# Attention's output projection: the bias added by a one-row product on TensorE in place of an add on VectorE

## The chip, the cores and the metric

One core of one Trainium2 chip. The metric is the device time of one execution in microseconds (us); a time of the kernel is the median of several runs.

## The reference

A language-model tower of two layers over 32 sequences of 256 tokens, 8192 tokens of 128 channels. The change lies in the attention of the second layer:

```python
h = h + _L1_attn_ref(_layernorm(h, axis=-1), w_qkv, b_qkv, w_dconv, w_proj, b_proj)

# in _L1_attn_ref, with 8 heads of 16 channels
qkv = x @ w_qkv + b_qkv
...
q = _l2norm(q)
k = _l2norm(k)
...
attn = jnp.einsum('nhld,nhle->nhde', k, v)
out = 0.5 * v + INV_PI * jnp.einsum('nhld,nhde->nhle', q, attn)
out = _l2norm(out)
out = out + dconv_v
out = out.transpose(0, 2, 1, 3).reshape(n, l, H * D)
out = out @ w_proj + b_proj
```

The last line is what matters: 128 channels are projected to 128, and the same 128 biases `b_proj` are added to every token. The result is then added to `h`. All of it is in f32.

## The kernel before

The kernel is a chain of stages; all engines meet at a barrier between two of them. The stage of the change is `attention_block`. Behind it comes `top2_experts`, which reads the table that this stage fills.

`attention_block` takes the tokens in 8 units of 1024, each as 8 tiles of 128 tokens by 128 channels. Every engine has a program of its own, written out in full, and the engines meet by semaphores. Each program is 11 calls of its `step(a, b, c, e)` with `step(n, n - 1, n - 2, n - 3)`: in one step unit a is loaded and normalized, unit b gets its queries, keys, values and the key-value product, unit c its outputs and the projection, and unit e the second norm and the router's logits. The order inside a step is fixed by hand, and each engine runs its instructions in that order.

What the change touches, with its neighbours:

- VectorE, `residual` (L1808): adds the shared experts' part to the loaded rows `h3`, which stay in SBUF until the unit is done.
- VectorE, `add_bias` (L1824): once ScalarE has read `h3` for the first norm (semaphore `xn`), adds the bias `bp`, which lies in all 128 partitions, to the whole unit, 128 partitions by 1024 elements. It stands near the end of the step, between `route` and `attention`.
- VectorE, `unit_keys` (L1854): scales the keys and signals `kn`. TensorE's `attention` (L2081) waits for it and forms the key-value products of the unit, signal `at`. VectorE's `attention` (L1859) waits for `at` and masks them.
- TensorE, `project` (L2122): waits for ScalarE's copy of the transposed outputs `cT`, then one product for each of the 8 tiles into PSUM banks 6 and 7, signal `pr`. Behind it in the step come the q transposes, the logits (L2140), half of the convolution's heads (L2106 to L2108), the key-value product (L2081) and the transposes of the next unit's input (L2038).
- VectorE, `projected` (L1892): waits for `pr` and adds banks 6 and 7 to `h3`.
- VectorE, `q_and_k` (L1830): waits for the q and k products (L2059) and adds their bias.
- VectorE, `choose` and `placed`: in the steps in which a group of two units, or later of one, ends, the router's choice and the places of the tokens in the table; the last of it writes into `rows` (L1997).
- POOL, `scatter` (L1784): for each group, when its rows are ready, two indirect DMAs for each tile. The groups are units 0 and 1, 2 and 3, 4 and 5, 6, 7.

An f32 product shows in the trace as two matmul records, each with its weight load.

Of the kernel before, what the change touches and what calls it, by code (L numbers as in the profile page):

```python
# [8 lines left out]
ALU = mybir.AluOpType  # L9
# [4 lines left out]
C = 128  # L14
# [5 lines left out]
UT = UNIT // P  # L20
# [41 lines left out]
def bc(ap, at, n):  # L62

    pat = [list(x) for x in ap.ap]
    pat.insert(at, [0, n])
    return bass.AP(tensor=ap.tensor, offset=ap.offset, ap=pat)
# [1490 lines left out]
def attention_block(nc, k, aw, band, shared, ybuf, table, ybuf2):  # L1557
# [4 lines left out]
    with Stage(nc, "att") as s:  # L1562
        wq, bq, wp, bp, wr, br = (aw[n] for n in ("wq", "bq", "wp", "bp", "wr", "br"))
        eps = s.sb("eps", [P, 1])
        mask = s.sb("mask", [P, P])
        h3 = s.sb("h3", [P, 4, UT, C])
# [10 lines left out]
        cT = s.sb("cT", [P, UNIT])  # L1577
# [22 lines left out]
        ps = s.pb("ps", [P, 8, 512])  # L1600
# [3 lines left out]
        S = {n: s.sem(n) for n in names}  # L1604
# [8 lines left out]
        there = lambda n: 0 <= n < NU  # L1613
# [6 lines left out]
        def group_ending(n):  # L1620

            for g, units in enumerate(GROUPS):
                if units[-1] == n:
                    return g
            return None
# [167 lines left out]
        def _(dve):  # L1793
# [11 lines left out]
            def residual(n):  # L1805
                if there(n):
                    dve.wait_ge(s_ld[n % 4], 16 * (n // 4 + 1))
                    dve.tensor_tensor(h3[:, n % 4, :, :], h3[:, n % 4, :, :], shared[:, n * UT:(n + 1) * UT, :], ALU.add)  # L1808
                    dve.drain()
                    norm_stats(h3[:, n % 4, :, :], bs1, ba1[:, n % 2, :, :], S["bn"])  # L1810

            def factors(n, ready, ba, rb, nb, done):
                if there(n):
                    dve.wait_ge(ready, n + 1)
                    dve.reciprocal(rb[:, n % 2, :], rb[:, n % 2, :])
                    dve.drain()
                    dve.scalar_tensor_tensor(nb[:, n % 2, :], ba[:, n % 2, :, 0], -1.0, rb[:, n % 2, :], ALU.mult,
                                             ALU.mult).then_inc(done, 1)

            def add_bias(n):  # L1820
                if there(n):

                    dve.wait_ge(S["xn"], n + 1)
                    dve.tensor_tensor(h3[:, n % 4, :, :], h3[:, n % 4, :, :], bc(bp[:, :], 1, UT), ALU.add)  # L1824

            def q_and_k(n, half):
                if there(n):
                    ts = slice(half * 4, half * 4 + 4)
                    dve.wait_ge(S["QK"], 2 * n + half + 1)
                    dve.tensor_tensor(qk[:, ts, :], bank(2).rearrange("p (t n) -> p t n", n=2 * C),  # L1830
                                      bc(bq[:, 0:2 * C], 1, 4), ALU.add).then_inc(S["qk"], 1)

            def values(n):
                if there(n):
                    dve.wait_ge(S["V"], n + 1)
                    if n >= 2:
                        dve.wait_ge(S["dc"], n - 1)
                    dve.tensor_tensor(v[:, n % 2, :, :], bank(2).rearrange("p (t n) -> p t n", n=C),
                                      bc(bq[:, 2 * C:3 * C], 1, UT), ALU.add).then_inc(S["v"], 1)

            def sums(n):
                if there(n):
                    dve.wait_ge(S["sq"], n + 1)
                    dve.tensor_reduce(rr[:, n % 2, :, :].rearrange("p t h -> p (t h)"), heads(sq[:, :, :]), AX,
                                      ALU.add).then_inc(S["ssq"], 1)

            def unit_keys(n):
                if there(n):
                    dve.wait_ge(S["rt"], n + 1)
                    dve.reciprocal(rr[:, n % 2, :, :], rr[:, n % 2, :, :])  # L1850
                    dve.drain()
                    kk = by_head(qk[:, :, C:2 * C])
                    dve.wait_ge(S["sq"], n + 1)
                    dve.tensor_tensor(kk, kk, bc(rr[:, n % 2, :, NH:2 * NH], 3, HD), ALU.mult).then_inc(S["kn"], 1)  # L1854
# [7 lines left out]
            def outputs(n):  # L1862
                if there(n):
                    dve.wait_ge(S["o"], n + 1)
                    dve.tensor_tensor(by_head(on[:, :, :]), bank(6).rearrange("p (t h e) -> p t h e", e=HD, h=NH),
                                      bc(rr[:, n % 2, :, 0:NH], 3, HD), ALU.mult)
                    dve.drain()
                    dve.scalar_tensor_tensor(on[:, :, :], v[:, n % 2, :, :], 0.5, on[:, :, :], ALU.mult,
                                             ALU.add).then_inc(S["o2"], 1)

            def out_sums(n):
                if there(n):
                    dve.wait_ge(S["osq"], n + 1)
                    dve.tensor_reduce(ro[:, :, :], by_head(osq[:, :, :]), AX, ALU.add).then_inc(S["oss"], 1)

            def unit_outputs(n):
                if there(n):
                    dve.wait_ge(S["ro"], n + 1)
                    dve.reciprocal(ro[:, :, :], ro[:, :, :])
                    dve.drain()  # L1880
                    oo = heads(on[:, :, :])
                    dve.tensor_tensor(oo, oo, bc(ro[:, :, :].rearrange("p t h -> p (t h)"), 2, HD), ALU.mult)
                    dve.drain()
                    dve.wait_ge(S["dc"], n + 1)
                    oo = by_head(on[:, :, :])
                    dve.tensor_tensor(oo, oo, bank(4).rearrange("p (h t e) -> p t h e", e=HD, h=NH), ALU.add)\
                        .then_inc(S["on"], 1)

            def projected(n):
                if there(n):  # L1890
                    dve.wait_ge(S["pr"], n + 1)
                    dve.tensor_tensor(flat(h3[:, n % 4, :, :]), bank(6), flat(h3[:, n % 4, :, :]), ALU.add)\  # L1892
                        .then_inc(S["h4"], 1)
                    dve.drain()

            def stats2(n):
                if there(n):
                    norm_stats(h3[:, n % 4, :, :], bs2, ba2[:, n % 2, :, :], S["bn2"])

            def logits(n):  # L1900
                if there(n):
                    first = 0 if len(GROUPS[-1]) == 1 and n >= NU - 2 else (n % 2) * UT
                    dve.wait_ge(S["lg"], n + 1)
                    dve.tensor_tensor(lg[:, first:first + UT, :], ps[:, 0, 0:UT * E1].rearrange("p (t e) -> p t e", e=E1),
                                      bc(br[:, :], 1, UT), ALU.add).then_inc(S["lgc"], 1)
                    dve.drain()
# [5 lines left out]
            def route(g):  # L1912
                if g is None:
                    return
                w = tiles_of(g)
                mine = slice(0, w)
                dve.tensor_reduce(f[:, mine], lg[:, mine, :], AX, ALU.max)
                dve.drain()
                dve.tensor_tensor(pr[:, mine, :], lg[:, mine, :], bc(f[:, mine], 2, E1), ALU.subtract)\
                    .then_inc(s_sub, 1)  # L1920
# [85 lines left out]
            def step(a, b, c, e):  # L2006
                stats2(e)
                q_and_k(b, 0)
                outputs(c)
                factors(e, S["sd2"], ba2, rb2, nb2, S["rb2"])  # L2010
                placed(group_ending(e - 1))
                out_sums(c)
                q_and_k(b, 1)
                unit_outputs(c)
                residual(a)
                values(b)
                factors(a, S["sd"], ba1, rb1, nb1, S["rb"])
                sums(b)
                projected(c)
                unit_keys(b)  # L2020
                logits(e)
                route(group_ending(e))
                add_bias(b)
                attention(b)
                choose(group_ending(e))

            for n in range(LAST):
                step(n, n - 1, n - 2, n - 3)
# [3 lines left out]
        def _(pe):  # L2032
            tile = lambda n, t: ps[:, n + t // 4, (t % 4) * P:(t % 4 + 1) * P]
            cols = lambda ap, t: ap[:, t * P:(t + 1) * P]
# [83 lines left out]
            def project(n):  # L2118
                if there(n):
                    pe.wait_ge(S["cT"], n + 1)  # L2120
                    for t in range(UT):
                        last = pe.matmul(tile(6, t), cols(cT[:, :], t), wp[:, :], start=True, stop=True)  # L2122
                    last.then_inc(S["pr"], 1)

            def transpose_norm(n):
# [304 lines left out]
```

## Time and profile before

| | |
|---|---|
| median of 3 runs | 1942.25 us (1939.56 to 1944.21) |
| the profiled execution | 1946.61 us, its span 1944.9 us |
| TensorE matmul (PE), busy in the span | 1429.9 us (74%) |
| TensorE weight load (PEld) | 1040.0 us (53%) |
| VectorE (DVE) | 1117.6 us (57%) |
| POOL | 1035.3 us (53%) |
| ScalarE (ACT) | 767.4 us (39%) |
| first and last start of L1824 | 1263.9 and 1479.9 us |

Busy times are of the one profiled execution; the span runs from its first to its last instruction. In a timeline, a bracket at the end of a row gives how long the engine had stood idle and which instruction released it. Records of the same kind that follow each other are merged into one row, with their count behind the x.

### The profile page before, as it was taken

The numbers are of one execution on the slowest core, as the hardware profiler recorded it, in microseconds if no ns is written. First come the engines' busy times: TensorE is split into PE (matmuls) and PEld (weight loads), VectorE is DVE, ScalarE is ACT, GpSimd is POOL, SyncE is SP. The second block draws the span as 40 slices with busy tenths as digits, with TensorE's granted clock in tenths as the row PEclk, the third lists the DMA queues.
The fourth block names the chain that finished last, engine by engine and source line by source line (L and its number), as shares of the span: only waits on it lengthen the run. The fifth ranks groups of instructions, "written<-read, shape, count | busy, mean of one in ns | idle before, by whom it ended". The sixth has DMA issues, their size and how long they took to land. (4 is left out here: it accounts for less than half of the span.)

```text
span 1944.9 us, 23959 instructions
## 1 busy us (share of the span) xinstructions
PE 1429.9 (74%) x7660; PEld 1040.0 (53%) x7660; DVE 1117.6 (57%) x2402; ACT 767.4 (39%) x1454; POOL 1035.3 (53%) x764
## 2 busy tenths in 40 slices
PE   2369999999956766658559988378775229999991
PEld 2247667666642434335436665277765207776671
DVE  3368888888816568579843333378897403333331
ACT  0036666666644542322333332235443213433330
POOL 6638888888851001100026887100544746877775
PEclk9669999999987878769769999599988559999996
DMA  8895000000000110120024554201121225555545
GB/s 70 49 159 100 0 0 0 0 0 0 0 1 0 44 44 13 39 57 1 0 66 84 93 89 66 49 11 44 62 61 42 67 74 84 84 80 85 88 61 111
DMA packets 171880, 96.23 MB, mean 49 GB/s; under 512 B 40162, under 2 KB 164323, under 8 KB 171747
## 3 DMA queue, kind: packets, MB, share of 16 engines
q0 software_dynamic: 40448, 32.60, 14.5%
q1 hardware_dynamic: 131362, 62.76, 14.1%
q8 instruction: 36, 0.59, 0.1%
q14 instruction: 34, 0.27, 0.0%
HBM read 46.02 MB, written 53.49 MB: 51 GB/s over the span
## 5 line engine op out<-in xcount | busy, mean ns | idle before, releaser
L340 DVE SCALAR_TENSOR_TENSOR cnx_y<-top_hT,tok_cw,cnx_y 128x1012 f32<-128x1012 f32 (+2 forms) x192 | 282.6, 1472 | 31.9 <-issue 24.1
L2267 POOL DMA_INDIRECT ybuf<-mo_yo,mo_ids x160 | 249.0, 1556 | 95.7 <-issue 48.3
L1784 POOL DMA_INDIRECT table<-att_rows,att_sloti x128 | 128.6, 1005 | 223.4 <-DVE att_rows L1997 185.6
L2281 ACT ACTIVATE mo_hs<-mo_psh,mo_b 128x512 f32<-128x512 f32 x160 | 109.9, 687 | 187.2 <-PE mo_psh L2333 187.2
L1414 POOL DMA_INDIRECT moe_xg<-xrows,top_idx x64 | 62.3, 973 | 178.5 <-POOLq L42 155.3
L2333 PE MATMUL mo_psh<-mo_xT,mo_w 128*128 128x512 f32 x320 | 146.9, 602 | 8.9 <-DVE mo_gw L2290 5.7
L2344 PE MATMUL mo_pso<-mo_w,mo_hs 128*128 128x128 f32 x1280 | 149.6, 275 | 1.4 <-DVE mo_yo L2301 1.4
L2344 PEld LDWEIGHTS mo_pso<-mo_w,mo_hs 128*128 128x128 f32 x1280 | 146.2, 192 | 2.1 <-DVE mo_yo L2301 1.6
L2297 DVE TENSOR_TENSOR mo_yo<-mo_pso,mo_b 128x512 f32<-128x512 f32 x40 | 27.7, 692 | 181.3 <-DMA ybuf<-mo_yo,mo_ids 151.0
L467 PE MATMUL cnx_pswide<-cnx_yn,cnx_w1c 128*128 128x512 f32 x256 | 124.1, 607 | 2.9 <-ACT cnx_gl L399 2.0
L434 POOL TENSOR_TENSOR cnx_w2s<-tok_w,cnx_gs 128x512 f32<-128x512 f32 x64 | 106.1, 1677 | 28.6 <-DVE cnx_gs L359 28.6
L474 PE MATMUL cnx_psout<-cnx_gl,cnx_w2s 128*128 128x256 f32 x512 | 117.4, 383 | 4.5 <-POOL cnx_w2s L434 4.5
L1424 POOL DMA_INDIRECT ybuf<-moe_yo,top_idx x64 | 101.5, 1586 | 35.4 <-issue 21.9
L474 PEld LDWEIGHTS cnx_psout<-cnx_gl,cnx_w2s 128*128 128x128 f32 x512 | 98.3, 192 | 31.5 <-issue 11.0
L381 ACT ACTIVATE cnx_junk<-cnx_gl 128x256 bf16<-128x256 f32 x256 | 103.3, 404 | 5.3
L861 POOL TENSOR_TENSOR lru_uu<-lru_ta,lru_tb 128x1024 f32<-128x1024 f32 x8 | 18.8, 2346 | 159.5 <-DVE lru_tb L917 159.5
L1447 ACT ACTIVATE moe_hs<-moe_psh,moe_b 128x512 f32<-128x512 f32 x64 | 44.0, 687 | 145.5 <-PE moe_psh L1510 145.5
L376 ACT ACTIVATE cnx_y<-top_hT,tok_cb,tok_cw 128x1024 f32 (+1 forms) x33 | 40.8, 1240 | 140.6 <-DVE cnx_yn L367 78.7
L2333 PEld LDWEIGHTS mo_psh<-mo_xT,mo_w 128*128 128x128 f32 x320 | 58.5, 193 | 69.3 <-issue 60.3
L442 POOL TENSOR_TENSOR cnx_rs<-cnx_rs,top_nhalf 128x8 f32<-128x8 f32 x32 | 84.8, 2649 | 5.0 <-issue 4.5
L452 POOL TENSOR_TENSOR cnx_g<-cnx_ss,top_half 128x8 f32<-128x8 f32 x32 | 74.4, 2326 | 20.1 <-ACT cnx_junk L381 20.1
L459 POOL TENSOR_TENSOR top_hT<-top_hT,cnx_out 128x1024 f32 (+1 forms) x32 | 75.2, 2349 | 7.0 <-ACT cnx_out L416 6.7
(407 smaller groups left out, 3271.1 us busy)
## 6 DMA issues: line engine op xcount, KB each, us to landing
table<-cnx_empty SPq DMA_DIRECT2D x8, 1370.0 KB, 23.6
mo_xg<-table SPq DMA_DIRECT2D x40, 274.0 KB, 3.1
moe_w<-L_ffn_w_dram SPq DMA_DIRECT2D x32, 256.0 KB, 3.1
ybuf<-lru_ho SPq DMA_DIRECT2D x8, 512.0 KB, 3.9
xrows<-lru_tb SPq DMA_DIRECT2D x8, 512.0 KB, 4.0
att_h<-ybuf SPq DMA_DIRECT2D x8, 512.0 KB, 4.9
ybuf<-att_h SPq DMA_DIRECT2D x8, 512.0 KB, 3.2
mo_w<-L_ffn_W_dram SPq DMA_DIRECT2D x16, 256.0 KB, 3.2
```

The costliest lines, as they stand in the source:

```text
L340: last = dve.scalar_tensor_tensor(dst[:, :, a:b], src[:, :, a + o:b + o], w["cw"][:, i.l, t:t + 1], dst[:, :, a:b], ALU.mult, ALU.add)
L381: last = act.activation(junk[:, h, b, :], gl[:, i.v, h, b * SEQ:(b + 1) * SEQ], ACT.Square, accum_out=ss[:, i.v, h, b:b + 1])
L434: last = pool.tensor_tensor(w2s[:, i.v, h, :, :], bc(w["w2"][:, i.l, h, :], 1, UB), bc(gs[:, i.v, h, :], 2, C), ALU.mult)
L442: pool.tensor_tensor(rs[:, i.v, :], rs[:, i.v, :], k["nhalf"][:, 0:UT], ALU.pow)\
L467: last = pe.matmul(ps_wide[:, c * 512:(c + 1) * 512], w1c[:, h * C:(h + 1) * C], yn[:, i.v, c * 512:(c + 1) * 512], start=True, stop=True)
L474: last = pe.matmul(ps_out[:, b * SEQ:(b + 1) * SEQ], w2s[:, i.v, h, b, :], gl[:, i.v, h, b * SEQ:(b + 1) * SEQ], start=(h == 0), stop=(h = ...
L1424: pool.indirect_dma_start(ybuf, bass.IndirectOffsetOnAxis(ap=idx[:, i, t:t + 1], axis=0), yo[:, i % 2, t, :], None, compute_op=ALU.add).th ...
L1784: pool.indirect_dma_start(table, bass.IndirectOffsetOnAxis(ap=sloti[:, m % 2, q, t:t + 1], axis=0), rows_out[:, m % 2, t, :], None).then_i ...
L2267: pool.indirect_dma_start(ybuf2, bass.IndirectOffsetOnAxis(ap=ids[:, i, t:t + 1], axis=0), yo[:, p.u, t, :], None, compute_op=ALU.add).the ...
L2281: act.activation(hs[:, p.u, m, :], psh[:, m, :], ACT.Gelu, bias=b1[:, p.e, m:m + 1])\
L2333: pe.matmul(psh[:, m, :], w1[:, p.e, m * P:(m + 1) * P], xT[:, p.u, :], start=True, stop=True).then_inc(s_hid[m], 1)
L2344: last = pe.matmul(pso[:, p.u, t * P:(t + 1) * P], hs[:, p.u, m, t * P:(t + 1) * P], w2[:, p.e, m, :], start=(m == 0), stop=(m == HT - 1))
```

## The change

In `project` each half of the unit (4 tiles, one PSUM bank of 512 columns) begins with a product whose stationary operand is one row of 128 ones and whose moving operand is the first row of `bp`, read four times over: it puts the bias into all 128 rows of the bank and starts the accumulation. The tiles' products then add to it. `add_bias` on VectorE goes, with its wait.

```diff
--- before.py
+++ after.py
@@ -1817,12 +1817,6 @@
                     dve.scalar_tensor_tensor(nb[:, n % 2, :], ba[:, n % 2, :, 0], -1.0, rb[:, n % 2, :], ALU.mult,
                                              ALU.mult).then_inc(done, 1)
 
-            def add_bias(n):
-                if there(n):
-
-                    dve.wait_ge(S["xn"], n + 1)
-                    dve.tensor_tensor(h3[:, n % 4, :, :], h3[:, n % 4, :, :], bc(bp[:, :], 1, UT), ALU.add)
-
             def q_and_k(n, half):
                 if there(n):
                     ts = slice(half * 4, half * 4 + 4)
@@ -2020,7 +2014,6 @@
                 unit_keys(b)
                 logits(e)
                 route(group_ending(e))
-                add_bias(b)
                 attention(b)
                 choose(group_ending(e))
 
@@ -2118,8 +2111,11 @@
             def project(n):
                 if there(n):
                     pe.wait_ge(S["cT"], n + 1)
-                    for t in range(UT):
-                        last = pe.matmul(tile(6, t), cols(cT[:, :], t), wp[:, :], start=True, stop=True)
+                    for c in range(2):
+                        pe.matmul(ps[:, 6 + c, :].rearrange("p (t n) -> p t n", n=C), k["ones"][0:1, :],
+                                  bc(bp[0:1, :], 1, 4), start=True, stop=False)
+                        for t in range(4 * c, 4 * c + 4):
+                            last = pe.matmul(tile(6, t), cols(cT[:, :], t), wp[:, :], start=False, stop=t % 4 == 3)
                     last.then_inc(S["pr"], 1)
 
             def transpose_norm(n):
```

## Rows read from the trace of the kernel before

**Rows 1.** Attention stage by windows: length, then PE, PEld, DVE, ACT, POOL busy us.

```profile
1228.00:1583.00 355.00, 208.40 (x1428) 190.90 (x1428) 240.45 (x639) 127.43 (x223) 130.89 (x144) 0.79 0.16 49
```

**Rows 2.** Timeline of VectorE, step 5: start, duration, engine, line, tiles, idle before.

```profile
1384.96 1.21 DVE L1892 TENSOR_TENSOR att_h<-att_ps,att_h 128x1024 f32<-128x1024 f32 x1
...
1387.28 1.23 DVE L1854 TENSOR_TENSOR att_qk<-att_qk,att_rr 128x1024 f32<-128x1024 f32 x1
...
1388.74 1.22 DVE L1824 TENSOR_TENSOR att_h<-att_h,top_bp 128x1024 f32<-128x1024 f32 x1
...
1390.65 0.69 DVE L1859 TENSOR_TENSOR att_am<-att_ps,att_mask 128x512 f32<-128x512 f32 x1 [0.69 <-PE att_ps L2081]
```

**Rows 3.** Timeline of TensorE, from step 5 into step 6.

```profile
1374.75 3.78 PE L2067 MATMUL att_ps<-top_wq,att_xT 128*128 128x128 f32 x16 [6.42 <-DVE att_qk L1830]
...
1381.22 2.05 PE L2122 MATMUL att_ps<-top_wp,att_cT 128*128 128x128 f32 x16 [0.24 <-ACT att_cT L1700]
...
1383.11 1.04 PE L2038 MATMUL att_ps<-top_ident,att_qk 128*128 128x128 f32 x8
...
1388.56 2.05 PE L2081 MATMUL att_ps<-att_v,att_qk 128*128 128x128 f32 x16
...
1392.60 1.99 PE L2059 MATMUL att_ps<-top_wq,att_xT 128*128 128x256 f32 x8 [1.11 <-ACT att_xT L1668]
```

**Rows 4.** Instructions of L1824, and what L1859 waits for (us in all, times).

```profile
L1824 DVE TENSOR_TENSOR att_h<-att_h,top_bp x8: 1217/1220/1227, 1263.9 to 1479.9; 128x1024 f32<-128x1024 f32 x8
...
  PE att_ps L2081: 7.9, 6
```

**Rows 5.** Timeline of TensorE: steps 2, 2, 2, 3, 3, 4, 6, 7.

```profile
1287.27 1.09 PE L2038 MATMUL att_ps<-top_ident,att_qk 128*128 128x128 f32 x8 [0.42 <-DVE att_v L1838]
...
1293.29 2.70 PE L2081 MATMUL att_ps<-att_v,att_qk 128*128 128x128 f32 x16 [2.30 <-DVE att_qk L1854]
...
1295.79 1.92 PE L2038 MATMUL att_ps<-top_ident,att_xa 128*128 128x128 f32 x8
...
1316.60 1.09 PE L2038 MATMUL att_ps<-top_ident,att_qk 128*128 128x128 f32 x8 [0.60 <-DVE att_v L1838]
...
1322.62 2.05 PE L2081 MATMUL att_ps<-att_v,att_qk 128*128 128x128 f32 x16 [0.52 <-DVE att_qk L1854]
...
1350.29 2.05 PE L2081 MATMUL att_ps<-att_v,att_qk 128*128 128x128 f32 x16 [0.51 <-DVE att_qk L1854]
...
1416.29 2.05 PE L2081 MATMUL att_ps<-att_v,att_qk 128*128 128x128 f32 x16 [0.58 <-DVE att_qk L1854]
...
1454.27 2.05 PE L2081 MATMUL att_ps<-att_v,att_qk 128*128 128x128 f32 x16 [0.41 <-DVE att_qk L1854]
```

**Rows 6.** Timeline of VectorE: step 4 and step 8.

```profile
1352.38 0.69 DVE L1859 TENSOR_TENSOR att_am<-att_ps,att_mask 128x512 f32<-128x512 f32 x1
...
1475.53 1.23 DVE L1892 TENSOR_TENSOR att_h<-att_ps,att_h 128x1024 f32<-128x1024 f32 x1 [1.03 <-PE att_ps L2122]
```

**Rows 7.** Timeline of VectorE and POOL at the end of the stage.

```profile
1501.72 0.96 POOL L1784 DMA_INDIRECT table<-att_rows,att_sloti  x1 [19.77 <-DVE att_rows L1997]
...
1528.06 0.22 DVE L1997 TENSOR_TENSOR att_rows<-att_hot 128x64 f32<-128x64 f32 x1
...
1581.64 0.96 POOL L1784 DMA_INDIRECT table<-att_rows,att_sloti  x1 [0.30 <-issue]
```

**Rows 8.** Instructions of L1031 and L2122: ns min/median/max, first and last start, shape.

```profile
L1031 PE MATMUL lru_ps<-rec_wout,lru_o x128: 275/275/378, 636.2 to 824.3; 65*128 65x128 f32 x128
...
L2122 PEld LDWEIGHTS att_ps<-top_wp,att_cT x128: 186/192/297, 1284.8 to 1511.1; 128*128 128x128 f32 x128
...
L2122 PE MATMUL att_ps<-top_wp,att_cT x128: 274/275/377, 1284.8 to 1511.2; 128*128 128x128 f32 x128
```

**Rows 9.** Timeline of TensorE in the second mixture of experts.

```profile
1608.97 3.60 PE L2333 MATMUL mo_psh<-mo_xT,mo_w 128*128 128x512 f32 x8
...
1612.41 0.60 PE L2322 MATMUL mo_psx<-top_ident,mo_xg 128*128 128x128 f32 x4
```

## The prediction

> **What bounds the kernel now.** I read the page first. Over the whole span TensorE is busier than VectorE, so the page alone doesn't say whom the change helps: it takes work from the one and gives it to the other. Both edits lie in the attention stage, from 1228 to 1583 us. There the view by windows has VectorE busy 240 us of 355 and TensorE 208 [rows 1]. Neither is full, so I went on to the timeline, step by step of the hand-written order. I number a step by n; it has unit b = n - 1 at `attention` and `add_bias` and unit c = n - 2 at `project`. `add_bias` thus runs in steps 1 to 8, `project` in steps 2 to 9.
>
> The reader is to see four things. First, in step 5 VectorE ends the scaling of the keys (L1854) at 1387.28 + 1.23 = 1388.51 [rows 2]; TensorE starts the key-value product (L2081) at 1388.56, and that takes 2.05 us [rows 3]. VectorE fills the meantime with a small evacuation and the added bias (L1824), and then stands still 0.69 us before L1859, because the product isn't there yet [rows 2]. That wait occurs in 6 of 8 steps, 7.9 us in all [rows 4]. In the other two, steps 4 and 6, `route` comes on top and both arrive together: in step 4 the product ends at 1350.29 + 2.05 = 1352.34 [rows 5] and L1859 starts at 1352.38 [rows 6]; step 6 repeats this.
>
> Second, between `project` and the key-value product TensorE has a chain of its own: q transposes, logits, four heads of the convolution. In step 5 it runs from 1381.22 to 1388.56 with no idle time noted [rows 3].
>
> Third, once the product ends, the next step hangs on it: TensorE's input transposes, ScalarE's copy, the q and k product, and VectorE's L1830, which waits for that. A late L1859 is a late step. The steps with a `choose` give VectorE a queue of its own behind L1859, but that starts when L1859 does.
>
> Fourth, the end of the stage is POOL's. Released by the routed rows of group 2 it starts its scatters at 1501.72 and starts the 64th at 1581.64, one in (1581.64 - 1501.72) / 63 = 1.27 us, with nothing but its own issue between them [rows 7]. So what is late up to step 8 moves the end of the kernel. What is late in step 9 is covered: the rows of group 3 are written at 1528.3 [rows 7], and POOL, with 32 scatters of group 2 before it, comes to them at 1501.72 + 32 x 1.27 = 1542.
>
> **What the change removes.** Eight adds of 1.22 us, 9.8 us of VectorE [rows 4]. I cost them at nothing. What covers each is the key-value product, which ends after the add in six steps and within 0.1 us of it in the other two. Without the add VectorE reaches L1859 earlier and waits longer for the same product, whose start depends on L1854, ahead of the add. If that cover were gone, a step would gain at most 1.22 us. The other edge, the wait for `xn`, goes too; it never ends last in the trace.
>
> **What it adds.** Per unit two products of one row by 512 columns, in front of each half of the projection and behind the wait for `cT`. An f32 product shows as two passes. No matmul in the trace has one partition. The nearest in that is L1031 with 65: a pass of 128 columns has a median of 275 ns, just as the full-height ones of the projection L2122 [rows 8], so I count nothing for the missing partitions. The nearest in columns is L2333: eight passes of 512 columns, started at 1608.97, with the next group on TensorE at 1612.41, are 3.44 us or 0.43 a pass [rows 9]. Two products are four passes: 4 x 0.43 = 1.72 us a unit. From below I take passes of 128 columns, 2.05 / 16 = 0.13 us each in the projection [rows 3], so 0.51 us a unit. From above, at the lower clock level 16 passes of 128 columns take 3.78 us (L2067) against 2.05 (L2122) [rows 3], nearly twice; I count twice, 3.44 us. I take 1.72: the columns match exactly, and the projection beside it runs at the higher level.
>
> Each pass has a weight load, 192 ns by the median [rows 8]. It is hidden by the pass before it: the projection's passes follow each other every 0.13 us [rows 3], less than one load. The Trainium skill, TensorE: Matmul & The Clock Gate, section Part 3 (Packing small matmuls), says a weight load overlaps running matmuls only where its row group differs; by that the four loads would stand open. This trace disagrees: loads of full height, which share their row groups with the running pass, would make a pass of the projection 0.19 us at least, and it takes 0.13.
>
> **Where 1.72 us becomes late.** The stall on TensorE is 1.72 less the idle time it has between `project` and the key-value product:
> - step 2 (c = 0): 0.42 before the q transposes and 2.30 before the product [rows 5], 2.72 in all: nothing late.
> - step 3: 0.60 + 0.52 = 1.12 [rows 5]: 0.60 late.
> - step 4: 0.42, as in step 2, + 0.51 = 0.93 [rows 5]: 0.79 late. VectorE was level with the product, so the lateness passes on whole; the missing add doesn't help, as VectorE only waits.
> - step 5: no idle time [rows 3]: 1.72 late.
> - step 6: 0.42, the same again, + 0.58 = 1.00 [rows 5]: 0.72 late.
> - step 7: 0.41 [rows 5]: 1.31 late.
> - step 8: here VectorE itself waits for the projection, 1.03 us before L1892 [rows 6]: 1.72 late.
> - step 9: 1.72 late, covered by POOL.
>
> Sum: 0.60 + 0.79 + 1.72 + 0.72 + 1.31 + 1.72 = 6.86 us. In steps 2 to 7 `projected` (L1892) itself isn't held: in step 5, the tightest, the projection would end at 1381.22 + 2.05 + 1.72 = 1384.99 and L1892 starts at 1384.96 [rows 2, 3].
>
> **The clock in step 2.** There TensorE stands idle 2.30 us, and the product then takes 2.70 us instead of 2.05, the eight input transposes 1.92 instead of 1.04 as those of q in step 5 [rows 3, 5]: the lower of its two levels for a moment. The bias passes fill 1.72 of the 2.72 us, leaving 1.00, and an idle time of 1.11 us behind step 5's product is followed by q and k passes at the higher level, 1.99 us [rows 3]. So I expect this dip to go, which shortens the chain to L1830 by 0.65 + 0.88 = 1.53 us. Bounds 0 and 1.53; I take 1.53, as the idle time left is nearer to 1.11 than to 2.30. Total: 6.86 - 1.53 = +5.3 us.
>
> The profiled execution took 1946.6 us (span 1944.9 and 1.7 around it), so it would take 1951.9. It lies 4.4 us above the median of the runs, 1942.25; the difference added to the median gives **1947.6 us**, 0.27% slower.
>
> **Rivals.**
> - No gain in step 2: +6.9, 1949.1 us. For it: one execution shows one such dip, and what brings it on isn't seen.
> - The bias passes cost more, loads open or the clock low. Four open loads of 0.19 us [rows 8] make it 1.72 + 0.76 = 2.48 us a unit; then the steps lose 1.36, 1.55, 2.48, 1.48, 2.07 and 2.48, less 1.53: +9.9, 1952.1 us. All at half clock, without that gain, would be six times 1.72 more and 0.72 in step 2: +17.9, 1960 us. For it: no load of one partition is in the trace. Against: the pace of the passes in the projection and in L2333 [rows 3, 9]. The rule on row groups cited above would bring this about.
> - Absorbed. If a pass is as cheap as 0.13 us, only steps 5, 7 and 8 are late, by 0.51, 0.10 and 0.51, less 1.53: -0.4, 1941.8 us. Or the clock holds through steps 5 and 7, whose value products (L2067) run at the lower one, 3.78 us against 2.05 [rows 3], which gives 1.73 us of slack in each and takes their 3.03 off: +2.3, 1944.5 us. Against the latter: 6.42 us of idle time precede that product [rows 3], and no bias pass falls there.
> - Faster: VectorE, not the product, sets the step. Place: L1859. Price: 8 x 1.22 = 9.8 us, so 1932.5 us. It decides as soon as the key-value product is done before VectorE would begin the add. For it: VectorE is the busier in this stage [rows 1]. Against: the wait at L1859 [rows 2, 4]. The Trainium skill, Perfetto Trace Analysis, section Identifying the Most-Contended Engine, would send one here: it names the engine with the highest occupancy as the one to relieve first. Here the trace doesn't bear it out: the idle time stands right behind the add.
>
> **Chances.** Forecast 0.42 (own range 1945 to 1950.5), no gain in step 2 0.20, dearer passes 0.10, absorbed 0.19, faster 0.09. A change under 0.2% (3.9 us) is about what a measurement of this kernel can't tell from none; the runs shown spread over 4.65 us. The forecast lies 1.4 us above that bound, so a third of it counts as no change. Slower: 0.28 + 0.17 + 0.10 = 0.55; no change: 0.14 + 0.03 + 0.18 = 0.35; faster: 0.09 + 0.01 = 0.10. From 1940.5 (the cheap passes and a microsecond for the spread) to 1952.5 (the open loads) the range leaves out the faster case, most of the half-clock one, and little else.
>
> **What would show it.** The four new passes at about 0.43 us between `cT` and the projection; the wait at L1859 growing from 7.9 us to about 22 (9.8 for the adds, 5.1 for the lateness of steps 3 to 7, less 0.65 in step 2); the first scatter of group 2 some 5 us later, counted from the start of the stage; POOL's 80 us behind it unchanged; in step 2 a product of 2.05 us. I am wrong if L1859 starts right behind L1904 without waiting, if the passes take as little as 0.13 us, or if POOL waits again after group 2.

## The result and the profile after

The changed kernel takes 1958.78 us (median of 6 runs) against 1943.23 for the kernel before, measured with it: 15.5 us or 0.80% slower by the medians; the ratio worked out from all runs is 1.0089, with a 95% interval of 1.0061 to 1.0118. The ratios below are of that kind. The direction was the one forecast; the size is three times the 5.3 us forecast, and lies outside the range. The profiled execution took 1958.64 us, with a span of 1956.9.

Lines below L1820 have numbers smaller by 6 or 7 in the changed file, and by 4 behind the projection: L1859 is now L1853, L1892 is L1886, L1854 is L1848, L2081 is L2074. The bias product is L2115, the projection L2118.

First the attention stage by windows, with the columns of [rows 1]. The work has moved as meant: TensorE (the first busy time) is up from 208 to 229 us, VectorE (the third) down from 240 to 232. The window is 12 us longer, but about 2 us of that lie behind POOL's last scatter: its 64th starts 1591.78 - 1581.64 = 10.1 us later (below, and [rows 7]).

```profile
1228.00:1595.00 367.00, 229.42 (x1460) 198.16 (x1460) 231.61 (x631) 127.86 (x223) 128.60 (x146) 0.78 0.16 48
```

The waits of VectorE in front of the masking, the counterpart of [rows 4] (us in all, times, longest): 7.9 us have become 23.3, in all eight steps. What VectorE no longer adds, it stands still for, and more.

```profile
DVE att_am L1853 <- PE att_ps L2074: 23.3, 8, 5.0
```

TensorE's timeline in step 2 (first five rows), step 5 (the next five) and step 7 (the last two), to be read against [rows 3, 5].

```profile
1281.87 2.07 PE L2115 MATMUL att_ps<-top_bp,top_ones 1*128 1x512 f32 x2 [1.11 <-ACT att_cT L1700]
1283.87 2.08 PE L2118 MATMUL att_ps<-top_wp,att_cT 128*128 128x128 f32 x8
1285.88 2.07 PE L2115 MATMUL att_ps<-top_bp,top_ones 1*128 1x512 f32 x2
1287.88 2.08 PE L2118 MATMUL att_ps<-top_wp,att_cT 128*128 128x128 f32 x8
1289.74 1.91 PE L2031 MATMUL att_ps<-top_ident,att_qk 128*128 128x128 f32 x8
...
1382.15 1.12 PE L2115 MATMUL att_ps<-top_bp,top_ones 1*128 1x512 f32 x2 [0.24 <-ACT att_cT L1700]
1383.20 1.16 PE L2118 MATMUL att_ps<-top_wp,att_cT 128*128 128x128 f32 x8
1384.29 1.12 PE L2115 MATMUL att_ps<-top_bp,top_ones 1*128 1x512 f32 x2
1385.34 1.16 PE L2118 MATMUL att_ps<-top_wp,att_cT 128*128 128x128 f32 x8
1386.34 1.04 PE L2031 MATMUL att_ps<-top_ident,att_qk 128*128 128x128 f32 x8
...
1459.73 0.74 PE L2099 MATMUL att_ps<-att_v,top_band 128*128 128x128 f32 x2
1461.01 2.84 PE L2074 MATMUL att_ps<-att_v,att_qk 128*128 128x128 f32 x16
```

From the first bias pass to the q transposes a unit takes 1386.34 - 1382.15 = 4.19 us in step 5, where the projection alone took 1383.11 - 1381.22 = 1.89 [rows 3]: the bias costs 2.30 us, not 1.72. Five more of the eight units take the same 4.18 or 4.19. In step 2 it is 1289.74 - 1281.87 = 7.87, and in step 9, up to the logits, 7.87 as well: nearly every pass takes about twice as long, and the granted clock is 0.50 in both stretches, the lower of TensorE's two levels. In step 7 the level falls further on, in the convolution (two passes in 0.74 us, otherwise 0.39 or 0.44) and the key-value product (2.84 instead of 2.05).

VectorE in step 5 shows what follows: L1886 now waits 0.62 us for the projection, and the masking 3.42 us for the key-value product, against no wait and 0.69 us before [rows 2].

```profile
1386.54 1.22 DVE L1886 TENSOR_TENSOR att_h<-att_ps,att_h 128x1024 f32<-128x1024 f32 x1 [0.62 <-PE att_ps L2118]
...
1393.66 0.69 DVE L1853 TENSOR_TENSOR att_am<-att_ps,att_mask 128x512 f32<-128x512 f32 x1 [3.42 <-PE att_ps L2074]
```

POOL's first and 64th scatter of group 2: 1591.78 - 1511.70 = 80.08 us, against 79.92 in [rows 7]. Behind the stage the chain stands as it did.

```profile
1511.70 0.96 POOL L1784 DMA_INDIRECT table<-att_rows,att_sloti  x1 [28.41 <-DVE att_rows L1991]
...
1591.78 0.96 POOL L1784 DMA_INDIRECT table<-att_rows,att_sloti  x1 [0.30 <-issue]
```

To place the 15.5 us I cut the stage into its steps: a step's length runs from the start of one masking to the start of the next (step 1 from the stage's first residual add; the last column from the masking of step 8 to POOL's first scatter of group 2). "Before, again" is a second profile of the kernel before, "changed, again" one of the changed kernel (both among the experiments below, as are the last three kernels).

| us | 1 | 2 | 3 | 4 | 5 | 6 | 7 | 8 | to scatter | sum |
|---|---|---|---|---|---|---|---|---|---|---|
| before | 36.19 | 28.32 | 28.67 | 27.67 | 38.27 | 27.73 | 37.98 | 26.30 | 19.06 | 270.2 |
| before, again | 32.42 | 27.65 | 27.84 | 27.66 | 38.25 | 27.72 | 37.97 | 26.30 | 19.05 | 264.9 |
| changed | 32.43 | 31.63 | 28.60 | 28.59 | 40.05 | 28.59 | 41.63 | 28.60 | 19.22 | 279.3 |
| changed, again | 36.18 | 30.05 | 31.87 | 28.60 | 38.93 | 31.84 | 39.50 | 31.87 | 19.22 | 288.1 |
| no bias | 32.60 | 27.66 | 27.80 | 27.67 | 37.91 | 30.19 | 38.21 | 26.30 | 19.23 | 267.6 |
| full height | 32.64 | 28.26 | 28.02 | 28.01 | 40.09 | 28.01 | 40.32 | 28.01 | 19.23 | 272.6 |
| padded | 34.39 | 27.66 | 28.00 | 29.65 | 38.97 | 29.64 | 40.57 | 28.01 | 19.23 | 276.1 |

The two profiles of the kernel before differ by 5.3 us in the first three steps alone, so the changed one is set against the undisturbed second: it loses 0.01, 3.98, 0.76, 0.93, 1.80, 0.87, 3.66, 2.30 in steps 1 to 8 and 0.17 behind them, 14.5 us. That is nearly the whole difference of the medians. The second changed one loses 23.2 us, but 3.8 of them in step 1, before the first bias product runs.

### The profile page after: what moved, and what is told of

Same layout as the page of the kernel before. It is cut to its first block and busy times, and to the rows that moved or that the text cites. A ratio compares the mean times of both kernels' runs of the same rounds, so it can differ in the third digit from the quotient of the medians.

```text
span 1956.9 us, 24015 instructions
## 1 busy us (share of the span) xinstructions
PE 1452.6 (74%) x7692; PEld 1050.4 (54%) x7692; DVE 1108.8 (57%) x2394; ACT 768.2 (39%) x1454; POOL 1031.2 (53%) x764
## 3 DMA queue, kind: packets, MB, share of 16 engines
q0 software_dynamic: 40448, 32.60, 14.5%
## 5 line engine op out<-in xcount | busy, mean ns | idle before, releaser
L2293 DVE TENSOR_TENSOR mo_yo<-mo_pso,mo_b 128x512 f32<-128x512 f32 x40 | 27.7, 692 | 184.7 <-DMA ybuf<-mo_yo,mo_ids 151.7
```

## The experiments

**No bias, and both.** One kernel keeps the projection of before and drops the adds; the other keeps the adds and has the changed projection.

```
# no bias: project as before, add_bias gone
for t in range(UT):
    last = pe.matmul(tile(6, t), cols(cT[:, :], t), wp[:, :], start=True, stop=True)
# both: the new project, and add_bias(b) back in the order
```

> Leaves out the projection's bias altogether: neither the add on VectorE nor the product on TensorE. Theory (the add is hidden behind the key-value product): the time of before, within 3 us, and the wait in front of the masking grows by about 9 us. Rival (VectorE's adds set the step): about 9.8 us below before, 1933.5 us.

> Has both, the add on VectorE and the one-row products on TensorE, so the bias is added twice. Theory (all of the loss comes from the products): the time of the changed kernel, about 1958 us, since the wait of 23 us in front of the masking leaves room for the adds. Rival (the missing add gives something back in the changed kernel): up to 9.8 us above the changed kernel, 1968 us.

Without any bias: 1945.11 us against 1942.42, ratio 1.0017 (1.0006 to 1.0029). With both: 1956.89, ratio 1.0086 (1.0062 to 1.0110), the changed kernel over again. Eight adds of 1.22 us taken out give nothing; put back, they cost nothing. The wait at the masking says it too: without the bias it is 18.0 us, against 5.6 in the undisturbed second profile of before. The adds are 9.8 us of the difference, and step 6 at the lower clock (next paragraph) about 2.5.

```profile
DVE att_am L1853 <- PE att_ps L2074: 18.0, 8, 3.7
...
DVE att_am L1859 <- PE att_ps L2081: 5.6, 6, 1.5
```

The kernel without bias is even a little slower than before. Its step 6 takes 30.19 us instead of 27.7, which is 2.5 of the 2.7 us, with a key-value product of 3.05 us. From 1406 to 1413 TensorE is busy throughout, and its granted clock is 0.54.

```profile
1410.24 3.05 PE L2074 MATMUL att_ps<-att_v,att_qk 128*128 128x128 f32 x16
```

The same kernel once more:

> The kernel without any bias again, for a second profile. Theory (the low clock in step 6 of its first profile is chance): step 6 takes 27.7 us as in the other steps of its kind. Rival: 30.2 us again, which would make the 0.17% of that kernel a matter of its clock.

1943.84 us in one run, with step 6 at 30.19 again. So it belongs to the kernel and isn't a chance of one execution; what brings the lower clock there stays open.

**The height of the bias product.** The one row against the whole matrix of 1/128 times a bias that stands in all 128 partitions, which gives the same sum. This is the kernel of full height.

```diff
-pe.matmul(ps[:, 6 + c, :].rearrange(...), k["ones"][0:1, :], bc(bp[0:1, :], 1, 4), start=True, stop=False)
+pe.matmul(ps[:, 6 + c, :].rearrange(...), k["mean"][:, :], bc(bp[:, :], 1, 4), start=True, stop=False)
```

> The bias product with all 128 rows: stationary 128 x 128 of 1/128, moving all 128 equal rows of the bias; the same columns and number of passes, the same result. Theory (a one-row product leaves the weight load behind it open, 0.2 us twice a unit, and is what lets the clock fall in steps 2 and 7): 3.6 us from the first bias pass to the q transposes instead of 4.2, no stretch at the lower clock level in steps 2 and 7, about 1949 us. Rival (only the time on TensorE counts, and the clock falls where it likes): about 0.5 us a unit less than the changed kernel, 1955 us.

1950.44 us, ratio 1.0034 (1.0023 to 1.0046): 8.0 us above before instead of 15.5. The stretches at the lower level in steps 2 and 7 are shorter, but not gone, as the theory had it: the unit of step 2 takes 5.27 us, the key-value product of step 7 2.63. TensorE's timeline in step 3:

```profile
1309.06 1.13 PE L2115 MATMUL att_ps<-top_bp,top_mean 128*128 128x512 f32 x2 [0.24 <-ACT att_cT L1700]
1310.03 1.05 PE L2118 MATMUL att_ps<-top_wp,att_cT 128*128 128x128 f32 x8
1310.92 1.02 PE L2115 MATMUL att_ps<-top_bp,top_mean 128*128 128x512 f32 x2
1311.78 1.05 PE L2118 MATMUL att_ps<-top_wp,att_cT 128*128 128x128 f32 x8
1312.67 1.04 PE L2031 MATMUL att_ps<-top_ident,att_qk 128*128 128x128 f32 x8
```

A unit takes 1312.67 - 1309.06 = 3.61 us, so the bias costs 3.61 - 1.89 = 1.72: the price of the prediction, but for a full-height product. The one row costs 0.58 more, three times a weight load of 0.19 [rows 8], and a unit has three changes of height: bias to projection, projection to bias, bias to projection. The weight loads show it. In the timeline of loads of the full-height kernel, the projection's first load starts at 1309.60, 0.43 us ahead of its first pass at 1310.03:

```profile
1309.06 0.30 PEld L2115 LDWEIGHTS att_ps<-top_bp,top_mean 128*128 128x128 f32 x2 [0.48 <-ACT att_cT L1700]
1309.60 0.19 PEld L2118 LDWEIGHTS att_ps<-top_wp,att_cT 128*128 128x128 f32 x1 [0.24 <-issue]
```

In the changed kernel, step 5, load and pass start together at 1383.20, once the bias passes are through:

```profile
1382.15 0.29 PEld L2115 LDWEIGHTS att_ps<-top_bp,top_ones 1*128 1x128 f32 x2 [0.48 <-ACT att_cT L1700]
1383.20 0.97 PEld L2118 LDWEIGHTS att_ps<-top_wp,att_cT 128*128 128x128 f32 x8 [0.76 <-issue]
```

**Half the rows, and one row padded with zeros.** Is it the one row alone, half the height as well, or the data? (The half-height product gives half the bias.)

```
# 64 rows:  k["mean"][0:64, :] with bc(bp[0:64, :], 1, 4)
# padded:   k["row0"][:, :] (row 0 ones, the other 127 zeros) with bc(bp[:, :], 1, 4)
```

> The bias product with 64 rows of 1/128 in place of one row of 1, so half the bias is added. Theory (a product of fewer rows than the next leaves the load behind it open, whatever the number of rows, and the clock cares for how much of the array works): about 4.2 us from the first bias pass to the q transposes, but the clock comes back as with 128 rows: between the one-row and the full-height kernel, about 1953 us. Rival (only the very flat product does it): 3.6 us and the time of the full-height kernel, 1950 us.

> The product of 128 rows again, but the stationary has ones in row 0 and zeros in the other 127: the same result, the same rows addressed, nearly no arithmetic. Theory (what counts is how many rows the instruction addresses): 3.6 us from the first bias pass to the q transposes and the time of the full-height kernel, 1950 us. Rival (what counts for the clock is the data that the array works on): the load is hidden as with full height, but the clock stays low through the projection of step 2 as with one row, 1953 to 1956 us.

64 rows: 1958.14 us, ratio 1.0075 (1.0060 to 1.0090). Padded: 1950.63, ratio 1.0039 (1.0026 to 1.0052), both beside 1943.22 for before. First the kernel of 64 rows, TensorE in steps 2 and 3:

```profile
1281.64 2.03 PE L2115 MATMUL att_ps<-top_bp,top_mean 64*128 64x512 f32 x2 [1.11 <-ACT att_cT L1700]
...
1313.30 1.12 PE L2115 MATMUL att_ps<-top_bp,top_mean 64*128 64x512 f32 x2 [0.24 <-ACT att_cT L1700]
1314.35 1.16 PE L2118 MATMUL att_ps<-top_wp,att_cT 128*128 128x128 f32 x8
...
1317.48 1.04 PE L2031 MATMUL att_ps<-top_ident,att_qk 128*128 128x128 f32 x8
```

Then the padded one, step 2:

```profile
1281.94 1.12 PE L2117 MATMUL att_ps<-top_bp,top_row 128*128 128x512 f32 x2 [1.11 <-ACT att_cT L1702]
...
1285.54 1.04 PE L2033 MATMUL att_ps<-top_ident,att_qk 128*128 128x128 f32 x8
```

Half height behaves as one row does, 1317.48 - 1313.30 = 4.18 us a unit, and in the clock too: the theory of a clock that comes back (1953 us) missed. 128 rows of which 127 are zero behave as full height, 1285.54 - 1281.94 = 3.60. What counts for the loads is how many rows the instruction addresses, not what stands in them. For the clock the padded kernel is no clean case: its step 2 runs at the higher level, but its key-value products take 2.84, 2.86, 2.55 and 2.91 us in steps 1, 4, 6 and 7, and its stage is 3.5 us longer than at full height.

**One row per tile.** Eight short bias products instead of two long ones, each in front of its tile's projection, so that the height changes at every second pass.

```
for t in range(UT):
    pe.matmul(tile(6, t), k["ones"][0:1, :], bp[0:1, :], start=True, stop=False)
    last = pe.matmul(tile(6, t), cols(cT[:, :], t), wp[:, :], start=False, stop=True)
```

> A one-row product of 128 columns in front of each of the 8 tile products instead of one of 512 in front of each four: the same columns, four times as many changes between one row and 128. Theory (each change from one row to 128 leaves a load open, 0.2 us): six more of them, 1.2 us a unit more, or 2.4 us if the change back costs the same; 8 to 15 us above the changed kernel, 1967 to 1974 us. Rival (the extra time is that of the one-row columns): the time of the changed kernel, 1958 us.

2023.05 us, ratio 1.0413 (1.0391 to 1.0435): 81 us slower than before, far more than any theory gave. TensorE in step 3:

```profile
1316.54 0.48 PE L2115 MATMUL att_ps<-top_bp,top_ones 1*128 1x128 f32 x2 [0.24 <-ACT att_cT L1700]
1316.95 0.49 PE L2116 MATMUL att_ps<-top_wp,att_cT 128*128 128x128 f32 x2
...
1318.61 0.49 PE L2116 MATMUL att_ps<-top_wp,att_cT 128*128 128x128 f32 x2
1319.03 0.79 PE L2115 MATMUL att_ps<-top_bp,top_ones 1*128 1x128 f32 x2
...
1326.13 1.91 PE L2031 MATMUL att_ps<-top_ident,att_qk 128*128 128x128 f32 x8
```

Up to 1319.03 two passes take 0.41 us (1316.95 - 1316.54), where two passes of the projection alone take 0.24 (1.89 / 16 each): the load is open whichever way the height changes. Then, with no idle time noted, the same passes take 0.79 us; the granted clock is 0.51 from 1320 to 1340, and the q transposes behind them still run at the lower level.

```profile
1320.00:1340.00 20.00, 20.00 (x85) 18.21 (x86) 5.39 (x6) 4.40 (x10) 0.00 (x0) 0.51 0.19 53
```

The full-height kernel, in its own step 3 between 1302 and 1332, is granted 1.00. So with products of few rows in every second place the clock comes down in the midst of work. That by itself isn't peculiar to them: it also fell without a pause in step 6 of the kernel without bias.

**Open loads with short passes.** The bias product cut to 8 columns, overwritten by the projection; no bias is added.

```
pe.matmul(ps[:, 6 + c, 0:8], k["ones"][0:1, :], bp[0:1, 0:8], start=True, stop=True)
# projection as before, start=True
```

> The one-row product shrunk to 8 columns a half, and its result overwritten by the projection, so the bias is left out: the changes of height stay, the columns go. Theory (the clock stays low in step 2 because of the long passes of less than full height): 2.7 to 2.8 us from the first bias pass to the q transposes in step 3, the low stretch of step 2 ends within the projection or isn't there, 1 to 2 us above before, about 1944 us. Rival (the opened loads are enough to keep the clock low): twice 2.75 us in step 2 and a late step 7, 1948 us or more.

1943.25 us, ratio 1.0004 (0.9990 to 1.0017): no difference. A unit takes 2.71 us, 0.82 more than the projection alone; the three open loads are 0.57 of it. TensorE's slack swallows that where there is any. In step 2 the unit takes 4.70 us, all of it at the lower level, and so do the q transposes behind it (1.92 us): shorter than with one row and 512 columns, but it doesn't end within the projection, as the theory wanted. It doesn't tell whether the few rows or the open loads lengthen that stretch, since it has fewer columns and the same loads.

**Twice the dose.** Two full-height products with half the value each.

```
for q in range(2):
    pe.matmul(ps[:, 6 + c, :].rearrange(...), k["half_mean"][:, :], bc(bp[:, :], 1, 4), start=q == 0, stop=False)
```

> Two full-height products per half (weights 1/256 each, so the sum is the same bias). Theory (once TensorE's slack in front of the key-value product is used up, each further microsecond there makes the step late by as much): 1.72 us a unit more on TensorE, 10 to 12 us above the run with one full-height product, 1960 to 1962 us. Rival (a good part of the products is still hidden behind VectorE and ScalarE): less than 6 us above it, under 1956 us.

1962.82 us, ratio 1.0100 (1.0085 to 1.0115): 19.6 us above before, where one full-height product is 8.0 above. A unit takes 5.32 us, 1.71 more, and steps 3, 4 and 8 grow by 1.71 or 1.72 (steps 5 to 7, where the lower level falls differently, by 0.80, 3.36 and 0.43): once the slack is gone, TensorE's time between `project` and the key-value product passes whole into the time of the kernel.

**The same kernels again.** To see what belongs to one execution:

> The kernel before, unchanged, for a second profile. Theory (the low clock at the key-value products of steps 1 and 2 in the first profile is chance): at least one of the two takes 2.05 us here, and the steps after it keep their lengths to 0.3 us. Rival (it belongs to the kernel): 3.4 and 2.7 us again.

> The changed kernel, unchanged, for a second profile. Theory (the low clock in steps 2 and 7 belongs to the one-row products): 7.9 us from bias to q transposes in step 2 and a key-value product of about 2.8 us in step 7 again. Rival (chance): elsewhere or not at all.

Before: 1940.81 us in one run. In step 2 the projection now runs at the lower level, the q transposes behind it and the key-value product don't:

```profile
1280.17 3.64 PE L2122 MATMUL att_ps<-top_wp,att_cT 128*128 128x128 f32 x16 [1.11 <-ACT att_cT L1700]
1283.65 1.04 PE L2038 MATMUL att_ps<-top_ident,att_qk 128*128 128x128 f32 x8
...
1288.66 2.05 PE L2081 MATMUL att_ps<-att_v,att_qk 128*128 128x128 f32 x16 [1.35 <-DVE att_qk L1854]
```

So the dip of [rows 5] (2.70 us for that product) is a chance of the first profile. The changed kernel: 1964.45 us in one run, with the long steps at 1, 3, 6 and 8 instead of 2 and 7. The theory that the lower level keeps its place in the order of work falls.

**Another order on TensorE.** The full-height bias, and half of the convolution moved behind the key-value product.

```
conv(b, range(0, 2)); attention(b); transpose_input(a); conv(b, range(2, 4))
```

> The full-height product, and on TensorE two of the four heads of the convolution moved from in front of the key-value product to behind the input transposes, where TensorE stands idle 1.11 us for ScalarE's copy. Theory (the loss sits in TensorE's chain in front of the key-value product): 1.33 us taken out of that chain in every step, at 0.2 us of delay for the next q and k product; steps 3, 4 and 6 no longer late, step 8 late by 1.7 us as it hangs on the projection itself; 3 to 5 us above before, 1946 to 1948 us. Rival (the q and k product behind it is as late as the two heads are long): 1955 us or more.

1952.94 us against 1941.82, ratio 1.0058 (1.0045 to 1.0072): a miss for theory and rival alike, and no better than the plain full-height kernel. TensorE in step 3 and step 5:

```profile
1320.78 3.78 PE L2074 MATMUL att_ps<-att_v,att_qk 128*128 128x128 f32 x16 [0.91 <-DVE att_qk L1848]
...
1390.63 2.03 PE L2074 MATMUL att_ps<-att_v,att_qk 128*128 128x128 f32 x16
```

Where the clock stays up (steps 5, 6 and 8: 37.93, 27.73 and 26.68 us) a step is about as long as before, as the theory has it. In steps 1 to 4 and 7 TensorE gets idle time in front of the product (0.34 to 2.56 us), the product takes 3.4 to 3.8 us, and the gain is gone; step 6 has 0.84 us of idle time there and a product of 2.05, so idle time alone doesn't tell which.

## Why the prediction was right and wrong

**Right: the adds were free.** The key-value product covers them; the kernel without any bias shows it at once. With this order of work, then, no cheaper way to bring in the bias can gain anything, and none of these did.

**Right: where the time is lost.** TensorE's chain from the projection to the key-value product holds the step, VectorE waits, POOL's 80 us stay, and step 9's lateness is covered, although VectorE waits there 11.8 us for the projection. That the wait at the masking came near the forecast (about 22 us, 23.3 measured) is in part luck: its base of 7.9 us holds the dips of the first profile (5.6 in the second), and the lateness of steps 3 to 7 is 8.0 us instead of 5.1. And `projected` is held in steps 2, 5 and 7 (by 3.16, 0.62 and 0.30 us), where the prediction had it free.

**Right in part: the lateness by step.** For a full-height product the forecast sum of 6.86 us would nearly have been met: that kernel loses 7.7 us in the stage. Two errors cancel within it, and the padded kernel's one profile has 11.2 us, with the lower level in other steps. The slack was underrated: idle time in brackets counts from the modelled end of the last pass. In step 4 of the kernel before, the projection starts at 1341.79 and alone takes 1.89, so TensorE is free at 1343.68 and begins the q transposes at 1344.27: 0.59 us of slack, where the bracket says 0.42.

```profile
1341.79 2.05 PE L2122 MATMUL att_ps<-top_wp,att_cT 128*128 128x128 f32 x16 [0.24 <-ACT att_cT L1700]
1344.27 1.09 PE L2038 MATMUL att_ps<-top_ident,att_qk 128*128 128x128 f32 x8 [0.42 <-DVE att_v L1838]
```

Estimated with 0.17 us more in each of two gaps (the second isn't worked out here), 0.60, 0.79 and 0.72 for steps 3, 4 and 6 become 0.26, 0.45 and 0.38; the full-height kernel lost 0.18, 0.35 and 0.29. So the lateness was overrated there; steps 2 and 7, at 0.61 and 2.35 against 0 and 1.31, made up for it.

**Wrong: "I count nothing for the missing partitions", and the load hidden by the pass before.** Each step from the thin product to full height or back leaves a load open, three a unit: 2.30 us instead of 1.72. In steps 3, 4, 6 and 8 the one row loses exactly 0.58 or 0.59 us more than full height (0.76 against 0.18, and so on), 2.3 us. The rival with open loads had four of them in mind; three were open, and with that its unit price of 2.48 was near.

The prediction rested on the wrong rows. L1031 with 65 partitions couldn't show it: its 32 passes take 639.82 - 636.18 = 3.64 us, 0.11 each, and the first load of the full-height L987 behind it starts 0.11 us ahead of its pass. Nor was it the nearest. The kernel before has L1000, with 64 rows by 512 columns between products of full height, and there the weight-load engine stands still for 0.76 us at each change of height, against 0.24 between full-height loads. Six passes take 665.50 - 662.53 = 2.97 us, 0.39 or two loads of 0.19 more than six of 0.43. So 64 rows leave the load behind them open and 65 don't, and the price stood in the trace of before. First the passes, then the loads:

```profile
636.18 3.81 PE L1031 MATMUL lru_ps<-rec_wout,lru_o 65*128 65x128 f32 x32 [0.33 <-ACT lru_hx L804]
639.82 3.60 PE L987 MATMUL lru_ps<-lru_hx,rec_win 128*128 128x512 f32 x8
```

```profile
639.71 0.30 PEld L987 LDWEIGHTS lru_ps<-lru_hx,rec_win 128*128 128x128 f32 x2
...
662.53 0.29 PEld L1000 LDWEIGHTS lru_ps<-lru_V,rec_bcw 64*128 64x128 f32 x2 [0.76 <-issue]
663.59 0.30 PEld L1000 LDWEIGHTS lru_ps<-lru_V,rec_bcw 128*128 128x128 f32 x2 [0.76 <-issue]
664.12 0.19 PEld L1000 LDWEIGHTS lru_ps<-lru_V,rec_bcw 128*128 128x128 f32 x1 [0.24 <-issue]
...
665.50 0.29 PEld L1000 LDWEIGHTS lru_ps<-lru_V,rec_bcw 64*128 64x128 f32 x2 [0.76 <-issue]
```

The prediction set aside a rule of the Trainium skill, TensorE: Matmul & The Clock Gate, Part 3 (Packing small matmuls): a weight load overlaps running matmuls only where its row group differs. The loads that stand open here, of one row or 64 beside 128, are as that rule has it; loads of full height behind full height, those of the 65 rows of L1031 behind each other and that of L987 behind them overlap all the same (0.13 and 0.11 us a pass, less than a load of 0.19). So the row against the rule was true, and didn't reach as far as I took it.

**Wrong: the clock.** The gain of 1.53 us rested on a dip that the second profile of before doesn't have. In its place the lower level lasts through bias and projection in step 2 and comes again in step 7: there the one row loses 3.98 and 3.66 us, where full height loses 0.61 and 2.35, 4.7 us in all, the open loads of these two steps included. Together with the 2.3 us of the loads in the other four that is 7.0 of the 7.5 us that lie between the two kernels' differences from before.

This is one pair of profiles: in the second profile of the changed kernel the lower level lies in other steps and costs more. The times say it more surely: the kernels of one or 64 rows (1956.9 to 1958.8 us) are 6 to 8 us above those of full height (1950.4 and 1950.6), more than the open loads account for. The granted clock of each step gives, as an estimate, the time at the lower level in steps 2 to 8: about 40 and 45 us in the two profiles of the changed kernel, 37 with both, 40 with 64 rows; 28, 35 and 35 at full height, padded and with twice the dose; 27 in the second profile of before. But it is 37 without any bias, so longer stretches go with thin products and don't need them. Whether the few rows or the open loads bring them about, or where in the work the clock happens to fall, is open.

**Open besides.** In step 5 the one row loses no more than full height (1.80 and 1.84 us), although its unit is 0.58 longer: there the full-height kernel's key-value product takes 2.69 us, in part at the lower level, and the changed one's 2.00, so the clock hides the loads. And the stage explains 14.5 of the 17.8 us between the two profiles, the rest lying before its start (1.7) and behind the first scatter (1.6), where the change has no work.

## What to carry to other kernels

An instruction taken off an engine is worth what waits right behind it: if the engine then stands still for another, the removal is worth nothing, and the other engine's new work costs in full. If a product of few rows (1 and 64 were measured) has to stand between full-height ones, pad it with zeros to full height; here that gave back 0.58 us a unit at the higher clock and about 8 us in all, though it stayed 7.4 us above the kernel before. Look through the whole trace for the nearest row, not only near the change. Don't count a gain on a clock dip that one profile shows; take a second profile first.

## What the hardware showed that I had not expected

A product of 1 or 64 partitions leaves the weight load open on either side of it (4.18 us a unit for both), one of 128 partitions doesn't (3.61), even if 127 of them are zeros (3.60), and behind the 65 of L1031 the load isn't open either. And TensorE's clock can fall while it works without a pause: in the kernel with one row per tile the same two passes go from 0.48 to 0.79 us within three microseconds, the granted clock is 0.51 behind that, and the kernel takes 81 us more. Without any thin product it fell in gapless work too: in step 6 of the kernel without bias it is 0.54 and 0.55 in the two profiles.
